# Attention value products moved next to the projections in a software-pipelined transformer block

## What was changed

The value products of a unit are issued at tiles 8 and 12 of their step and at tiles 0 and 4 of the next, directly in front of the projection or transpose of the same tile. So TensorE has four interruptions a unit, where it had eight. The value results are complete two tiles later, and therefore their copy (`take_pv`) moves from tile 2 to 4, the second transpose of value results (`turn_pv`) from tile 4 to 8, and the query or key projection that stood at tile 8 of steps 0 and 2 comes to tile 4; the waits for the `work` bank follow the new order.

```diff
--- before.py
+++ after.py
@@ -503,18 +503,18 @@
                                 wait(act, max_in[g % 2], (16 * (s - 2 + 2 - g % 2)) if isinstance(s, int)
                                      else 64 * i + 16 * (g - g % 2))
                             act.copy(m_hi[:, :], max_bank(g)).then_inc(m_hi_ok, 1)
-                        if t == 2 and live(s - 3, UNITS):
+                        if t == 4 and live(s - 3, UNITS):
                             take_pv(s - 3)
 
                         if live(i, B):
-                            if (g, t) in ((0, 8), (0, 12)):
+                            if (g, t) in ((0, 4), (0, 12)):
                                 take_qk(i, 2 + ((g, t) == (0, 12)))
                             if (g, t) in ((1, 0), (1, 4)):
                                 take_v(i, int((g, t) == (1, 4)))
                         if live(i + 1, B):
                             if (g, t) in ((1, 8), (1, 12)):
                                 take_x(i + 1, int((g, t) == (1, 12)))
-                            if (g, t) in ((2, 8), (2, 12)):
+                            if (g, t) in ((2, 4), (2, 12)):
                                 take_qk(i + 1, int((g, t) == (2, 12)))
                         if live(i - 1, B) and (g, t) in ((3, 0), (3, 8)):
                             take_attn(i - 1, int((g, t) == (3, 8)))
@@ -759,8 +759,8 @@
                                 take_b1()
                         if t == 3 and live(s - 1, UNITS):
                             take_max(s - 1, g)
-                        if g in (0, 2) and t in (1, 5) and live(i - 1, B):
-                            take_pv(UB * (i - 1) + g + t // 4, g + t // 4, i - 1)
+                        if g in (0, 2) and t in (1, 9) and live(i - 1, B):
+                            take_pv(UB * (i - 1) + g + t // 8, g + t // 8, i - 1)
                         if live(i + 1, B):
                             if (g, t) == (0, 2):
                                 wait(dve, x_in[1], 16)
@@ -969,12 +969,21 @@
                                 pe.wait_ge(bias_ok, 3)
                             if (g, t) == (1, 0):
                                 pe.wait_ge(w_lo_ok, 4)
+                        if t in (0, 4) and live(s - 3, UNITS):
+                            sum_values(s - 3, (g + 1) % UB, T - 2 + t // G, i if g == 3 else i - 1)
+                        if t in (8, 12) and live(s - LAG, UNITS):
+                            sum_values(s - LAG, (g + LAG) % UB, (t - 8) // G, i if g >= LAG else i - 1)
                         if t % G == 0:
                             project(i, g, t)
-                        if g in (0, 2) and t in (0, 4) and live(i - 1, B):
-                            u = UB * (i - 1) + g + t // G
-                            if t == 4:
-                                wait(pe, attn_ok, u)
+                        if g in (0, 2) and t in (0, 8) and live(i - 1, B):
+                            u = UB * (i - 1) + g + t // 8
+                            if t == 8:
+                                if g == 0 and live(i, B):
+                                    wait(pe, qk_ok, 4 * i + 3)
+                                elif g == 2 and live(i + 1, B):
+                                    wait(pe, qk_ok, 4 * i + 5)
+                                else:
+                                    wait(pe, attn_ok, u)
                             elif g == 0:
                                 wait(pe, x1_ok, 2 * i - 2)
                                 wait(pe, qk_ok, 4 * i + 2 if live(i, B) else 0)
@@ -991,10 +1000,6 @@
                             turn_y(0, int(t == 4), work)
                         if t == 2 and live(s - 1, UNITS):
                             turn_max(s - 1, (g + 1) % 2, g)
-                        if t == 2 and live(s - 3, UNITS):
-                            sum_values(s - 3, (g + 1) % UB, T - 1, i if g == 3 else i - 1)
-                        if t in (6, 10, 14) and live(s - LAG, UNITS):
-                            sum_values(s - LAG, (g + LAG) % UB, (t - 6) // G, i if g >= LAG else i - 1)
 
             def hidden_bias(m):
 
@@ -1010,12 +1015,13 @@
 
 
                 if live(i, B):
-                    if (g, t) == (0, 8):
+                    if (g, t) == (0, 4):
                         wait(pe, qk_ok, 4 * i + 2)
-                        wait(pe, attn_ok, UB * i - 2)
+                        wait(pe, attn_ok, UB * i - 3)
                         project_qk(i, 2)
                     if (g, t) == (0, 12):
                         wait(pe, qk_ok, 4 * i + 3)
+                        wait(pe, attn_ok, UB * i - 2)
                         project_qk(i, 3)
                     if (g, t) == (1, 0):
                         wait(pe, qk_ok, 4 * i + 4)
@@ -1030,12 +1036,13 @@
                     if (g, t) == (1, 12):
                         wait(pe, xm_lo_ok, 2 * i + 3)
                         turn_x(i + 1, 1)
-                    if (g, t) == (2, 8):
+                    if (g, t) == (2, 4):
                         wait(pe, xm_lo_ok, 2 * i + 4)
-                        wait(pe, attn_ok, UB * i)
+                        wait(pe, attn_ok, UB * i - 1)
                         project_qk(i + 1, 0)
                     if (g, t) == (2, 12):
                         wait(pe, qk_ok, 4 * i + 5)
+                        wait(pe, attn_ok, UB * i)
                         project_qk(i + 1, 1)
                 if live(i - 1, B):
                     if (g, t) == (3, 0):
```

## What the kernel has to compute

```python
xn = _modulate(_layernorm(x, ln1_w, ln1_b), shift_a, scale_a)
q, k, v = heads(xn @ wq + bq), heads(xn @ wk + bk), heads(xn @ wv + bv)
scores = einsum('bhqd,bhkd->bhqk', q, k) / sqrt(16)
attn = softmax(scores)
out = einsum('bhqk,bhkd->bhqd', attn, v)
x = residual + (out @ wo + bo)
xn = _modulate(_layernorm(x, ln2_w, ln2_b), shift_f, scale_f)
x = x + (gelu(xn @ w1 + b1) @ w2 + b2)
```

## Baseline

| | |
|---|---|
| time, median of 3 | 729.32 us (728.09 to 729.55) |
| profiled execution | 730.31 us, span 728.2 us |
| TensorE (PE) busy | 699.7 us, 96% |
| VectorE (DVE) busy | 486.2 us, 67% |
| ScalarE (ACT) busy | 445.5 us, 61% |
| GpSimd (POOL) busy | 273.3 us, 38% |
| granted TensorE clock, mean | 0.962 of full |
| chain that ended last | PE 77%, DVE 12%, issue 5% |
| value matmuls (L916) | x1024, 137.3 us busy |

### One profiled run, no edit

One profiled execution on the slowest core, in us unless ns is written; L12 is line 12 of the kernel. 1 busy time (PEld: TensorE's weight loads), 2 busy tenths in 40 slices (PEclk: granted clock), 3 DMA queues, 4 the chain that ended last, 5 costly groups with the idle time before them and its releaser, 6 DMA issues.

```text
span 728.2 us, 13984 instructions
## 1 busy us (share of the span) xinstructions
PE 699.7 (96%) x4304; PEld 429.2 (59%) x4304; DVE 486.2 (67%) x937; ACT 445.5 (61%) x830; POOL 273.3 (38%) x234
## 2 busy tenths in 40 slices
PE   7999999999999999999999999999999999999997
PEld 7865434445444444444444544534378999999996
DVE  4167697887888888879788788788233545445410
ACT  3202677767777776867776777777954454445542
POOL 3563207306215223420630620310054566646653
PEclk8675799999999999999999999999999999999999
DMA  8322331222112211222122212220000000000001
GB/s 308 100 59 70 128 78 47 52 66 58 46 48 59 69 45 44 62 66 49 44 59 65 53 44 56 63 60 2 3 1 1 30 30 7 22 29 29 29 1 58
DMA packets 25143, 38.93 MB, mean 53 GB/s; under 512 B 6646, under 2 KB 10012, under 8 KB 25116
## 3 DMA queue, kind: packets, MB, share of 16 engines
q1 hardware_dynamic: 22876, 32.82, 17.4%
q10 hardware_dynamic: 2240, 5.77, 2.0%
HBM read 8.67 MB, written 4.19 MB: 18 GB/s over the span
## 4 chain that ended last, share of the span: by engine, by line
PE 77%; DVE 12%; issue 5%; ACT 1%; SPq 1%; POOL 1%; DMA 1%; DVEq 1%; ACTq 0%
PE work L848 14%; PE scores L848 12%; PE pv L916 12%; PE shifted L952 12%; PE scores L934 8%; DVE neg_max L754 7%; PE shifted L1129 6%; PE pv L1129 3%; PE scores L1129 3%; PE work L905 1%; PE work L867 1%; ACT probs L497 1%; SPq L310 1%; DVE at_lo L636 1%; PE pv L1004 1%
## 5 line engine op out<-in xcount | busy, mean ns | idle before, releaser
L754 DVE TENSOR_REDUCE neg_max<-scores 128x1 f32<-128x512 f32 x512 | 330.5, 683 | 89.3 <-PE scores L934 88.6
L497 ACT ACTIVATE probs<-shifted 128x512 f32<-128x512 f32 x504 | 276.7, 601 | 78.3 <-PE shifted L952 75.9
L934 PE MATMUL scores<-k_stack,q_stack 48*128 48x512 f32 x512 | 199.7, 473 | 12.8 <-DVE neg_max L754 9.5
L952 PE MATMUL shifted<-q_stack,k_stack 50*128 50x512 f32 x504 | 195.7, 459 | 0.1
L952 PEld LDWEIGHTS shifted<-q_stack,k_stack 50*128 50x128 f32 x504 | 81.2, 186 | 126.4 <-ACT probs L497 106.0
L916 PE MATMUL pv<-probs,v_ones 128*32 128x512 f32 x1024 | 137.3, 608 | 0.8 <-ACT probs L497 0.7
L433 POOL TENSOR_TENSOR q_stack<-probs,q_stack 128x512 fp32r<-128x512 f32 x64 | 82.8, 1299 | 99.7 <-ACT probs L573 94.7
L934 PEld LDWEIGHTS scores<-k_stack,q_stack 48*128 48x128 f32 x512 | 81.1, 191 | 33.3 <-DVE neg_max L754 25.6
L570 ACT ACTIVATE q_stack<-scores,b_now 128x512 fp32r<-128x512 f32 x64 | 44.1, 690 | 87.0 <-PE scores L848 87.0
L342 POOL TENSOR_TENSOR rstd<-mean_var,eps 128x4 f32<-128x4 f32 x16 | 3.2, 201 | 169.1 <-DVE mean_var L600 169.1
L356 POOL TENSOR_TENSOR q_hi<-q_lo,zero 128x512 fp32r<-128x512 f32 x16 | 16.6, 1039 | 95.9 <-ACT q_lo L460 95.9
(11 more groups left out here) (171 smaller groups left out, 1182.3 us busy)
## 6 DMA issues: line engine op xcount, KB each, us to landing
q_stack<-q_hi SPq DMA_DIRECT2D x128, 64.0 KB, 2.3
k_stack<-k_hi SPq DMA_DIRECT2D x128, 64.0 KB, 2.2
q_stack<-q_lo SPq DMA_DIRECT2D x64, 64.0 KB, 2.3
k_stack<-k_lo SPq DMA_DIRECT2D x64, 64.0 KB, 2.3
out_dram<-resid ACTq DMA_DIRECT2D x8, 512.0 KB, 2.7
probs<-in_L_cond_w_dram SPq DMA_DIRECT2D x2, 1024.0 KB, 9.5
resid<-in_x_dram SPq DMA_DIRECT2D x1, 2048.0 KB, 7.8
resid<-in_x_dram SPq DMA_DIRECT2D x1, 1536.0 KB, 14.8
```

The source lines that it names most:

```text
L497: act.activation(probs[:, kt % 2, h, :], bank[:, :], ACT.Exp, scale=float(HD) ** -0.5).then_inc(exp_ok, 1)
L754: dve.tensor_reduce(neg_max[:, g % 2, col:col + 1], score_bank(g, t)[:, :], AX.X, ALU.max, negate=True).then_inc(max_ok, 1)
L934: pe.matmul(score_bank(g, t)[:, :], q_stack[rows, g, pair, P * qt:P * qt + P], k_stack[rows, g, pair, :], start=True, stop=True).then_inc( ...
L952: pe.matmul(shifted_bank(i, slot, t)[:, :], k_stack[rows, slot, pair, P * kt:P * kt + P], q_stack[rows, slot, pair, :], start=True, stop=T ...
```

## Timing with the edit

Slower: a run takes 11.7% more time than it did.

The changed kernel takes 814.95 us (median of four, 813.44 to 822.11) where the kernel before takes 729.43: a ratio of 1.117, with a 95% interval of 1.109 to 1.125. That is 85.5 us slower. The profiled execution took 822.11 us and was the slowest: its mean granted clock was 0.940, that of the others 0.943 to 0.954.

What follows compares the result with a forecast made beforehand. TensorE was taken to set the pace in attention (97.17 of 100 us busy). About 64 us of stalls against 26 saved gave plus 38 on 729.3; it predicted 766 us, between 740 and 790.

Steps and rivals of the forecast that it cites:

- a stall of "0.5 us or more" in each of 128 groups: Attention, fourth pair of four back-to-back tiles: waits for banks the first pair used, about 64 us in all.
- saved switch: TensorE in attention: one switch between kinds of product fewer per four tiles, about 0.2 us each, at most 26 us.
- The start of a step: Second tile of each step: transposed maxima and tighter reuse of banks may add some time; no size given.
- its exponential free a bank even later: ScalarE in attention: the exponential frees its bank about 1.5 us after launch, against some 1.3 us for a score bank.
- The other side: Attention: vector engines rarely drain, banks are free in time, saved switches remain; 729.3 less 26, 703 us, chance 0.16.

## Afterwards

### Why the prediction had the direction right and the size wrong

**The main cause.** TensorE has three PSUM banks for scores, and VectorE frees one about 1.3 us after the launch of its product. Before, a block of other matmuls came after every two tiles, and the maximum was ready behind it. With value product and projection in one place, four tiles run back to back, and the fourth score waits for the first maximum: 0.74 us from the third score to the fourth where 0.24 is possible, and four tiles with a transpose of x take 3.40 us where they took 2.91. With the projections moved to the value products, not the values to the projections, the kernel took 791.4 us against 730.3: 61 us of the loss of 85.5. In the profiled executions of these two, whose mean clocks were equal (0.961 and 0.962), it was 68 us. That kernel shares the grouping with the changed one, and not the late values; one addition on VectorE stands two tiles later in it, which is taken up under the clock.

**The mechanism was forecast, and its size was too small.** The forecast was slower, by 38 us: a stall of "0.5 us or more" in each of 128 groups, 64 us, less 26 us for one saved switch in each, 0.3 us net. (729.3 and 38 make 767, where it wrote 766.) The direction held. The stall of the score was 0.50 us, as estimated. But its pair suffers too: the product beside it stands behind the score in TensorE's program, and behind the stall it mostly starts later (0.08 to 0.24 us in eleven of the sixteen groups of a batch), so that the following block starts later as well, 0.42 us behind a late product where it is 0.33 behind a pair that starts together. Net, the four tiles above lost 0.49 us (3.40 less 2.91), and the mean over all sixteen groups of an inner batch at full clock was 0.59 (9.4 us a batch with the projections moved, and 9.5 in the changed kernel with one addition of VectorE moved behind two maxima, which kept the clock up, as told below). The forecast had 0.3. Times 128, 0.49 is 63 us and 0.59 is 76, where the forecast said 38 and the runs at near equal clock 68 to 72; the first and the last batch lose less. This term of the sum was mis-sized.

**The saved switch is real, and half of it is visible.** In the kernel before, the first two matmuls of a projection start 0.34 us apart (the forecast read 0.23 for all six), so 0.11 is lost on entering a block, and 0.08 on leaving it. In the changed kernel the third pair follows the second after 0.24 us, where 0.33 passed ahead of a block. The other 0.1 us falls into the stall of the fourth pair. The Trainium skill ("TensorEngine Tiling (Array Packing)", section "Key Properties") says that changing the tiling mode drains TensorE; the trace agrees, with about 0.1 us on either side of a block.

**The clock was missing from the sum.** The forecast took TensorE at full clock, as it is before from 82 us of the span on. In the profiled execution of the changed kernel the granted clock fell to half, from 2.4 to 1.2 GHz, 15 times after 100 us, for 54.6 us in all. At half the clock at most half of that is lost, 27 us. It was the slowest execution, so this is the upper end. Between profiled executions the sum closes: the span was 728.2 us before (mean clock 0.962), 796.1 with the projections moved (0.961) and 820.0 in the changed kernel (0.940). Beside the 68 us for the grouping, 24 are left; at most 19 of them are the clock (820.0 times 0.060, less 796.1 times 0.039), and by estimate about 5 the long stalls of the next paragraph themselves (1.53 us and not 0.76, once in each of six or seven batches). These windows show one fall, around a stall of 1.53 us:

```profile
311.00:314.00 3.00, 1.47 (x12) 0.61 (x12) 2.79 (x5) 1.57 (x3) 0.00 (x0) 1.00 0.18 44
314.00:318.80 4.80, 3.98 (x25) 1.59 (x21) 3.22 (x8) 2.30 (x5) 0.00 (x0) 1.00 0.45 108
318.80:322.20 3.40, 3.40 (x13) 1.83 (x6) 1.41 (x4) 1.07 (x2) 0.00 (x0) 0.50 0.19 46
322.20:326.00 3.80, 3.45 (x22) 1.43 (x20) 2.88 (x10) 2.50 (x5) 0.20 (x1) 1.00 0.00 0
```

TensorE was busy 1.47 of 3.00 us, then 3.98 of 4.80 between further short stalls, and then worked 3.4 us without a gap at a clock of 0.50: the value matmuls and the query projection, most of whose products stood 0.43 us apart, not 0.23.

At the end of a batch one maximum is queued on VectorE behind an addition, and this makes the stall of 1.53 us. That it is part of the cause was shown by shortening it. With the addition moved behind the last two reductions of a batch it is 0.93 us; the kernel then took 803.8 us against 815.0, the profiled execution had three falls and not 15, and the mean clock was 0.955 and 0.958 in its two executions against 0.940 to 0.954 in those of the changed kernel. By estimate, 4 to 5 us of the 11 won is the stall itself (0.6 us in each of seven or eight batches). The kernel with the projections moved idled as much in all (49.9 us of TensorE in the six inner batches, against 47.4 in the changed one) and its clock never fell there; its longest stall was 0.76 us. So the sum of idle time doesn't decide, and how it is gathered does. Transposing the maxima at tile 4 of a step, not 2, left the falls behind the long stall and changed the time by only 3 us, since it moved the waits and didn't shorten them: with the addition moved in both and the clock nearly whole, the first four tiles of a step took 1.1 us less and the next four 1.1 us more. Why the clock fell behind some of these stalls and not behind others is open; the kernel with only the maxima taken over 256 of 512 columns had one fall too, with no idle stretch over 1.09 us. The Trainium skill ("TensorE: Matmul & The Clock Gate", section "A second HAM failure mode: psum-queue depth-cycling") tells of a kernel whose clock went up and down because TensorE idled briefly, often, while cycling through its PSUM banks. The changed kernel agrees, with 15 falls and no idle stretch over 1.62 us; the kernel with the projections moved, which idled briefly as often and kept its clock, shows that this alone is not enough.

**The start of a step was named and not priced.** "The second tile of each step, with its transposed maxima, may add some": it did, though at tiles 3 and 4 (0.98 us before tile 3 and up to 1.38 before tile 4). With the addition moved, five inner batches at full clock took 68.4 us each against 58.9. The first four tiles of a step took 1.08 us more than before, the other groups of four tiles 0.43 us on average. Four times the difference is 2.6 us a batch, by estimate some 20 us in eight batches, which the forecast left at nothing.

**ScalarE's part came second.** The forecast had its exponential free a bank even later, after 1.5 us. It does, but the score beside it stalled first, and TensorE's idle time put down to exponentials was 1.0 us in the changed kernel. With the row maxima taken over 256 of 512 columns it was 4.0 us and the kernel took 775.0 us; with the exponentials cut to 256 columns as well it took 756.8.

**What was no cause.** ScalarE's idle time behind the value products, 139 us on the page after, looked like a lead: the later value product holds the buffer of probabilities. With the values at their old tiles and the projections moved to them, so that the four interruptions were kept, it was gone from the page, and the kernel was still 61 us slower than before. The change also moves a query or key projection to tile 4 and a transpose of value results to tile 8; with this alone, and the value products back at their old tiles, the kernel took 728.9 us against 730.3, no difference.

**The other side.** The forecast said the kernel would be faster, 703 us, if VectorE and ScalarE rarely drained. They drain in nearly every group, and the banks are late all the same: VectorE's idle time behind scores doubled, from 88.6 to 177.5 us. Even with maxima and exponentials over 256 of 512 columns the changed kernel took 756.8 us against 713.0 for the kernel before with the same halves: a maximum begins about 0.56 us after the launch of its product at half the width as at the full, so the fourth score still waited (0.47 us instead of 0.24), and half of what was left lay in the first four tiles of the steps.

### What to carry to other kernels

Count how many products run back to back against the banks that hold them, and compare the latency of emptying one bank (launch to freed, 1.3 us here) with the time in which TensorE fills the others (0.8 us here): other matmuls between short runs are no overhead but the cover for that latency. A saved switch between kinds of matmul was worth about 0.2 us here, a stalled bank 0.5 us and the lateness that it handed on. Multiply by a mean over all groups, not by one clean place: 0.49 us at one, 0.59 on average. Where a change makes TensorE stall, also price the clock, and look for the longest single stall first: an addition moved behind two reductions on VectorE gave back 11 us.

### What was not expected of the hardware

The granted clock fell to half in a stage in which TensorE was 89% busy (88.69 of 100 us) and never idle for longer than 1.62 us at a time, and in another kernel with about the same total of idle time it didn't fall in that stretch at all. And a stall of one of two products that run side by side cost more than its own length, since its partner mostly started 0.08 to 0.24 us after it: by estimate 0.69 us was lost against the unhindered 2.71 us of four tiles (2.91 less 0.2 for the switch), where the wait itself was 0.50.
